# Values products on odd steps, output projection over four steps, the moved tile turned ahead of the maximum

## The chip, the core and the metric

One Trainium2 chip, one of its cores. The core has TensorE (PE in the profile; PEld is its weight load), VectorE (DVE), ScalarE (ACT), GpSimd (POOL) and SyncE (SP), which run at the same time, each in the order of its own program, and wait for one another at semaphores. The metric is the time on the device in microseconds of one call.

## What is computed

A decoder of two layers on 512 tokens (two sequences of 256) of width 512, in float32: an attention of 32 small heads, a product of two quantised operands, a feed-forward of two quantised stages, then the two attentions that the change is about, and a last feed-forward with low-rank mixtures. Cut to the two attentions, with the repetition of key heads left implicit:

```python
# first attention: 32 heads of 128, 8 key-value heads, keys from a paged cache
q = (x @ wq.T).reshape(b, l, NH, HD);  k = (x @ wk.T)...;  v = (x @ wv.T)...
q = apply_rope(q, cos, sin);           k = apply_rope(k, cos, sin)
k_full = concat([k_cache[block_idx], k]);  v_full = concat([v_cache[block_idx], v])
attn = softmax(q @ k_full.T / sqrt(HD));   x = x + (attn @ v_full) @ wo.T

# second attention: keys and values from context and tokens, 8 key-value heads
kv = concat([context, latents])
q, k, v = rms_norm(latents @ Wq), rms_norm(kv @ Wk), kv @ Wv
x = x + softmax(q @ k.T * scale) @ v @ Wo
```

## The kernel before

Nearly all products are made in three passes (`three`, L726): each float32 operand is split into a high and a low part, and the product is high x high, high x low and low x high. So every operand that comes out of PSUM or memory costs a copy (`...h`, ScalarE or POOL) and a subtraction (`...l`, VectorE or POOL) before TensorE can use it.

The two attentions (`attention`, L518; `A4` and `A5`) run over eight groups each, one group for each key-value head. A group has 16 steps (`NQT`): four query heads times four tiles of 128 tokens, 768 keys each. `body` is called for a "first" group, a loop over "mid" groups, a "last" one, and before and after them "pro" and "epi" for work that belongs to the group after or before. Each engine has its own `body` (`attn_pe` L766, `attn_act` L895, `attn_dve` L992, `attn_pool` L1121, `attn_sp` L1295), and the order in which it stands there is the order in which the engine works.

A tile t goes this way. Step t: TensorE's `scores` into one of two score banks, by the parity of t, free when the exponential of t-2 is done; VectorE's maximum (`maxes`, L1050; in the second attention also `nmx`), ScalarE's exponential (`exps`, L934). Step t+1: VectorE's reciprocal of the sum (`recip`, L1068) and POOL's product (`norm`). Then the tile is turned. An odd tile is turned by TensorE (`turn`, L871) at step t+3 (`LAG`). An even tile is turned by a trip through memory: SP's `move` (L1298) writes and reads it in another order, and VectorE finishes it with 32x32 transposes (`moved_turned`, L1072) at step t+5 (`LAG_MOVED`). Both kinds land in the same pair of banks `TP`, in turn, and from there ScalarE makes `PTh` (`turned_hi`) and VectorE `PTl` (`turned_lo`, L1082), after which the banks are free for the next tile.

Other items of work are laid on steps by `attention_plan` (L146): `q` (query head), `pv` (values product of a pair of tiles, then `oTh` on ScalarE and `oTl` on VectorE), `wo` (output projection of a tile of tokens, which VectorE adds to `X`), `kv` (keys and values of the next group), `ktr` (turn of its keys, then `KTh` and `KTl`), `ssq` (sum of squares of the queries, second attention). They share two banks `MS` in the order of the plan, one and the other in turn; an item waits (`bank_free`, L784) until the item two places before it has been read out, which for a `pv` is `oTl`. VectorE's steps are, in this order:

```python
lagged(kind, moved_turned, g, t, LAG_MOVED, by_moving)
if own:
    maxes(g, t)
...  # recip(g, t - 1)
...  # early items
lagged(kind, turned_lo, g, t, LAG, by_matmul)
lagged(kind, turned_lo, g, t, LAG_MOVED, by_moving)
...  # at VSTEP the low part of the values; then late items
```

ScalarE's are: early items, the copies `PTh`, at `VSTEP` the values' high part, the exponential, late items. TensorE's: scores, early items, the turn, late items.

Of the kernel before, what the change touches and what calls it, by code (L numbers as in the profile page):

```python
# [137 lines left out]
LAG_MOVED = 5  # L138
VSTEP = 5

# [5 lines left out]
def attention_plan(n_kv, n_ktr, kv_steps, normed):  # L146
# [4 lines left out]
    late = {s: [] for s in range(NQT)}  # L151
# [5 lines left out]
    for p in range(NQT // 2):  # L157
        s = 2 * p + LAG_MOVED + 1
        late[s % NQT].append(("pv", p, -(s // NQT)))
# [3 lines left out]
    for t in range(NT):  # L163
        late[VSTEP].append(("wo", t, -1))
    for j, s in enumerate(kv_steps):
# [14 lines left out]
def build(nc, a):  # L180
    with ExitStack() as ctx:
# [65 lines left out]
        wk4 = keep("wk4", [P, 1])  # L247
        wk5 = keep("wk5", [P, 1])
# [8 lines left out]
        XTh = keep("XTh", [P, KC, T], F32R)  # L257
# [338 lines left out]
        def cols5(t, k):  # L596
# [3 lines left out]
        A4 = attention(0, False, OwnSems(sem, "a4", False), a["wq1"], a["wkv1"], a["wo1"],  # L600
                       2, 6, 2, [8, 12], XTh, XTl, cols4, wk4)

        A5 = attention(NKV, True, OwnSems(sem, "a5", True), a["wq2"], a["wkv2"], a["wo2"],
                       12, 12, 4, [6, 8, 9, 10, 12, 13], XCh, XCl, cols5, wk5)

# [140 lines left out]
        def lagged(kind, step, g, t, lag, chosen):  # L746

            q = (t - lag) % NQT
            if not chosen(q):
                return  # L750
            if t >= lag and present(kind, 0):
                step(g, q)
            if t < lag and present(kind, -1):
                step(g - 1, q)
# [11 lines left out]
        def attn_pe(pe, A):  # L766
# [32 lines left out]
            def item(kind, u, g):  # L799
# [46 lines left out]
                else:  # L846
                    if i == 0:
                        pe.wait_ge(s.o_lo, 8 * G + 8)
                        pe.wait_ge(s.wo_split, REP * G + REP)
                    bank_free(kind, u, g)  # L850
                    three(pe, m, [(oTh[h][:, i * P:(i + 1) * P], oTl[h][:, i * P:(i + 1) * P],
# [140 lines left out]
        def attn_dve(v, A):  # L992
# [101 lines left out]
            def body(kind, g):  # L1094
                own = kind in ("first", "mid", "last")
                for t in range(NQT):
                    lagged(kind, moved_turned, g, t, LAG_MOVED, by_moving)
                    if own:
                        maxes(g, t)
                    if t == 0 and present(kind, -1):  # L1100
                        recip(g - 1, NQT - 1)
                    if own and t >= 1:
                        recip(g, t - 1)
                    for u in plan.early[t]:
                        item(kind, u, g)
                    lagged(kind, turned_lo, g, t, LAG, by_matmul)
                    lagged(kind, turned_lo, g, t, LAG_MOVED, by_moving)
                    if own and t == VSTEP:
# [12 lines left out]
        def attn_pool(pool, A):  # L1121
# [87 lines left out]
            def body(kind, g):  # L1209
# [18 lines left out]
                for t in range(1, NQT):  # L1228
# [7 lines left out]
                    if not A.normed and t == 4 and more:  # L1236
                        rotated_keys(g + 1)
                    if t in (6, 8, 9, 10):
                        split_wo(g, (6, 8, 9, 10).index(t))
                    if t in (11, 12) and more:  # L1240
                        split_wq(g + 1, t - 11)
                    if A.normed and t in (7, 9, 10, 11, 13, 14) and more:
                        rms_keys(g + 1, (7, 9, 10, 11, 13, 14).index(t))
                    if not A.normed and t == 13 and more:
# [50 lines left out]
        def attn_sp(sp, A):  # L1295
            s = A.s
# [12 lines left out]
            def body(kind, g):  # L1309
# [16 lines left out]
                if more:  # L1326
                    load_wq(sp, A, g + 1, 0)
                load_wo(sp, A, g, 2)
                move(g, 6)
                if more:  # L1330
                    load_wq(sp, A, g + 1, 1)
                load_wo(sp, A, g, 3)
                move(g, 8)
                if not more:
                    A.load_next(sp)
                move(g, 10)
                if more:
                    load_wq(sp, A, g + 1, 2)
                move(g, 12)
                move(g, 14)  # L1340
# [939 lines left out]
```

## Time and profile before

| | |
|---|---|
| Time, median of 3 runs | 1741.02 us (1740.21 to 1741.42) |
| The profiled execution's own time | 1743.7 us |
| Its span, first to last instruction | 1741.9 us |
| TensorE, busy | 1525.3 us, 88% |
| VectorE, busy | 1119.0 us, 64% |
| ScalarE, busy | 805.0 us, 46% |
| GpSimd, busy | 829.8 us, 48% |
| Mean granted TensorE clock | 0.963 |
| Chain that ended last | PE 64%, DVE 20%, issue 7%, ACT 4%, POOL 2%, DMA 1% |

Busy time is an average over stages with different limits, and a busy TensorE is not one at its peak: its matmuls overlap, and their ends are modelled. What a change is worth is read from the stage it is in: which wait there ends last. The chain is the path of work that ended last, followed back from the last instruction.

### The profile page before, as it was taken

To read this page: it belongs to the slowest core of one execution; us is meant where nothing else is said; L and a number is where in the kernel's file an instruction comes from. 1 tells how busy PE (TensorE), PEld (TensorE's weight loads), DVE (VectorE), ACT (ScalarE), POOL (GpSimd) and SP (SyncE) were. 2 spreads that over 40 slices of the span, in tenths; PEclk is the share of its full clock that TensorE was granted. 3 is DMA by queue.
4 is the path that set the end of the run, shared out by engine and by line. 5 is a ranking of instruction groups with operands and counts; after the bars stand their busy time and mean duration, and the time that the engine had idled before them with its cause. 6 is when DMAs were issued, how large, how long until landed. Compare 5 with 4: busy or idle time off the path is not lost.

```text
span 1741.9 us, 30028 instructions
## 1 busy us (share of the span) xinstructions
PE 1525.3 (88%) x9200; PEld 1332.2 (76%) x9208; DVE 1119.0 (64%) x2408; ACT 805.0 (46%) x1805; POOL 829.8 (48%) x998
## 2 busy tenths in 40 slices
PE   6898799889889898898878989899999989898968
PEld 5555587778778787787767888888888888787856
DVE  7765885766676666666664665656666575766654
ACT  3564462544454544545432454444444453544431
POOL 3576353745455454544433644545363544544430
PEclk9899999999999999999989999999999999999988
DMA  3100352333343433334331332322323232322230
GB/s 138 43 1 1 118 181 70 124 128 110 117 139 105 128 110 126 101 119 136 115 104 40 107 110 83 106 79 84 108 81 117 76 110 73 110 90 84 93 98 25
DMA packets 114455, 169.29 MB, mean 97 GB/s; under 512 B 8498, under 2 KB 74418, under 8 KB 113874
## 3 DMA queue, kind: packets, MB, share of 16 engines
q1 hardware_dynamic: 114386, 168.44, 29.5%
q8 instruction: 35, 0.57, 0.1%
q14 instruction: 34, 0.28, 0.1%
HBM read 117.03 MB, written 51.38 MB: 97 GB/s over the span
## 4 chain that ended last, share of the span: by engine, by line
PE 64%; DVE 20%; issue 7%; ACT 4%; POOL 2%; DMA 1%; DVEq 0%; ACTq 0%; another core or an unknown queue 0%; POOLq 0%; SPq 0%
PE bank L730 17%; PE bank L732 16%; PE bank L731 16%; PE bank L878 6%; DVE bank L1080 4%; DVE PTl L1089 3%; DVE negm L1057 3%; PE bank L1815 3%; POOL P L1456 2%; PE bank L1842 2%; ACT oTh L931 1%; DVE negm L1065 1%; ACT KVraw L920 1%; PE bank L1704 1%; PE bank L1769 1%
## 5 line engine op out<-in xcount | busy, mean ns | idle before, releaser
L1201 POOL TENSOR_SCALAR PR<-PR,lrec 128x768 f32<-128x768 f32 x256 | 232.4, 908 | 623.3 <-DVE lrec L1070 622.5
L965 ACT ACTIVATE PTh<-bank 128x512 fp32r<-128x512 f32 (+1 forms) x512 | 223.3, 489 | 308.7 <-PE bank L878 179.5
L1089 DVE TENSOR_TENSOR PTl<-bank,PTh 128x512 fp32r<-128x512 f32 (+1 forms) x512 | 258.4, 547 | 13.2 <-ACT PTh L965 8.9
L730 PE MATMUL bank<-PTh,Vh 128*128 128x256 f32 x768 | 230.6, 300 | 7.2 <-issue 3.3
L731 PE MATMUL bank<-PTl,Vh 128*128 128x256 f32 x768 | 223.5, 291 | 0.0
L732 PE MATMUL bank<-PTh,Vl 128*128 128x256 f32 x768 | 223.0, 290 | 0.0
L878 PE MATMUL bank<-ident,PR 128*128 128x128 f32 x768 | 118.3, 294 | 108.6 <-DVE PTl L1089 108.6
L730 PE MATMUL bank<-KTh,qTh 128*128 128x512 f32 (+1 forms) x512 | 179.2, 350 | 18.8 <-DVE KTl L1028 14.6
L878 PEld LDWEIGHTS bank<-ident,PR 128*128 128x128 f32 x768 | 90.7, 149 | 126.8 <-DVE PTl L1089 81.2
L731 PE MATMUL bank<-KTl,qTh 128*128 128x512 f32 (+1 forms) x512 | 175.6, 343 | 0.0
L732 PE MATMUL bank<-KTh,qTl 128*128 128x512 f32 (+1 forms) x512 | 173.7, 339 | 0.0
L730 PEld LDWEIGHTS bank<-PTh,Vh 128*128 128x128 f32 x768 | 154.8, 202 | 10.1 <-issue 6.9
L731 PEld LDWEIGHTS bank<-PTl,Vh 128*128 128x128 f32 x768 | 154.5, 201 | 2.3
L732 PEld LDWEIGHTS bank<-PTh,Vl 128*128 128x128 f32 x768 | 153.4, 200 | 0.0
L948 ACT ACTIVATE PR<-bank,nmx,qsc 128x768 f32<-128x768 f32 x128 | 127.4, 995 | 56.2 <-DVE nmx L1062 55.9
L1035 DVE TENSOR_TENSOR oTl<-bank,oTh 128x256 fp32r<-128x256 f32 x128 | 54.3, 425 | 134.8 <-ACT oTh L931 134.8
L1080 DVE STREAM_TRANSPOSE bank<-PD 128x512 f32<-128x512 f32 (+1 forms) x256 | 133.7, 568 | 0.9 <-DMA PD<-moved 0.8
L1065 DVE TENSOR_REDUCE negm<-bank 128x1 f32<-128x768 f32 x128 | 120.4, 940 | 19.9 <-PE bank L732 19.9
L952 ACT ACTIVATE PR<-bank,negm 128x768 f32<-128x768 f32 x128 | 115.8, 905 | 30.0 <-DVE negm L1065 30.0
L1057 DVE TENSOR_REDUCE negm<-bank 128x1 f32<-128x768 f32 x128 | 119.8, 936 | 14.3 <-PE bank L732 14.3
L1008 DVE TENSOR_TENSOR qTl<-bank,qTh 128x512 fp32r<-128x512 f32 x64 | 44.3, 692 | 125.4 <-ACT qTh L909 63.2
L730 PEld LDWEIGHTS bank<-KTh,qTh 128*128 128x128 f32 x512 | 98.1, 192 | 34.6 <-issue 19.2
(260 smaller groups left out, 3977.7 us busy)
## 6 DMA issues: line engine op xcount, KB each, us to landing
moved<-PR SPq DMA_DIRECT2D x128, 384.0 KB, 2.6
PD<-moved SPq DMA_DIRECT2D x128, 384.0 KB, 3.0
WQraw<-in_wq SPq DMA_DIRECT2D x64, 256.0 KB, 3.1
WOraw<-in_wo SPq DMA_DIRECT2D x64, 256.0 KB, 3.8
WKVraw<-in_wkv SPq DMA_DIRECT2D x16, 512.0 KB, 4.2
GUraw<-in_gu SPq DMA_DIRECT2D x8, 896.0 KB, 4.9
WDraw<-in_wd SPq DMA_DIRECT2D x7, 512.0 KB, 3.2
C2raw<-in_ctx SPq DMA_DIRECT2D x1, 2048.0 KB, 11.8
```

The costliest lines, as they stand in the source:

```text
L730: pe.matmul(out, lh, rh, start=start and i == 0, stop=False)
L731: pe.matmul(out, lh, rl, start=False, stop=False)
L732: ins = pe.matmul(out, ll, rh, start=False, stop=stop and i == n - 1)
L878: ins = pe.transpose(TP[half][:, (j - blocks[0]) * P:(j - blocks[0] + 1) * P], PR[:, t % 4, j * P:(j + 1) * P], ident[:, :])
L948: act.activation(dst, src, ACT.Exp, bias=nmx[:, t % 4:t % 4 + 1], scale=qsc[:, h % 2, qt:qt + 1], accum_out=lsum[:, t % 4:t % 4 + 1]).then ...
L952: act.activation(dst, src, ACT.Exp, bias=negm[:, t % 4:t % 4 + 1], accum_out=lsum[:, t % 4:t % 4 + 1]).then_inc(s.exp_done, 1)
L965: act.activation(PTh[:, p % 2, lo:hi, (t % 2) * P:(t % 2 + 1) * P], TP[half][:, 0:(hi - lo) * P].rearrange("p (k n) -> p k n", n=P), ACT.C ...
L1057: v.tensor_reduce(negm[:, c:c + 1], src, AX.X, ALU.max, negate=True)\
L1065: v.tensor_reduce(negm[:, c:c + 1], src, AX.X, ALU.max, negate=True)\
L1080: v.transpose(dst, src[:, :, lo:hi, :]).then_inc(s.m_turned, 1)
L1089: v.tensor_tensor(PTl[:, p % 2, lo:hi, c], TP[half][:, 0:(hi - lo) * P].rearrange("p (k n) -> p k n", n=P), PTh[:, p % 2, lo:hi, c].bitcas ...
L1201: pool.tensor_scalar(PR[:, t % 4, :], PR[:, t % 4, :], lrec[:, t % 4:t % 4 + 1], 1.0, ALU.mult, ALU.mult).then_inc(s.pn, 1)
```

## The change

The values product of a pair goes from the even step 2p+6 to the odd step 2p+7; the values' split (`VSTEP`) from step 5 to 6. The four `wo` items, all on step 5 before, go to steps 4, 5, 7 and 8, and the wait for `oTl` that stood ahead of all four is divided: `wo` 0 waits for pair 6, `wo` 2 for pair 7. The `kv` items go to steps 9 and 12 in the first attention and 8 to 13 in the second. On VectorE the reciprocal comes first in a step, then the moved tile's transposes and its `PTl`, and then the maximum. POOL's splits of `wo` and of the next group's `wq`, its `rms_keys` and two of SP's loads move to later places.

```diff
@@ -136,7 +136,8 @@
 
 LAG = 3
 LAG_MOVED = 5
-VSTEP = 5
+VSTEP = 6
+WO_STEPS = (4, 5, 7, 8)
 
 
 def by_matmul(t):
@@ -155,13 +156,13 @@
 
         early[NQT - 1 if c < 2 else 0].append(("ktr", c, int(c < 2)))
     for p in range(NQT // 2):
-        s = 2 * p + LAG_MOVED + 1
+        s = 2 * p + LAG_MOVED + 2
         late[s % NQT].append(("pv", p, -(s // NQT)))
     for h in range(REP):
         if normed:
             late[(4 * h - 1) % NQT].append(("ssq", h, int(h == 0)))
     for t in range(NT):
-        late[VSTEP].append(("wo", t, -1))
+        late[WO_STEPS[t]].append(("wo", t, -1))
     for j, s in enumerate(kv_steps):
         late[s].append(("kv", j, 1))
     order = []
@@ -598,10 +599,10 @@
 
 
         A4 = attention(0, False, OwnSems(sem, "a4", False), a["wq1"], a["wkv1"], a["wo1"],
-                       2, 6, 2, [8, 12], XTh, XTl, cols4, wk4)
+                       2, 6, 2, [9, 12], XTh, XTl, cols4, wk4)
 
         A5 = attention(NKV, True, OwnSems(sem, "a5", True), a["wq2"], a["wkv2"], a["wo2"],
-                       12, 12, 4, [6, 8, 9, 10, 12, 13], XCh, XCl, cols5, wk5)
+                       12, 12, 4, [8, 9, 10, 11, 12, 13], XCh, XCl, cols5, wk5)
 
 
         LN1, LNQ, LNF, LN4, LN5, LN6 = range(6)
@@ -845,8 +846,9 @@
                             PTl[:, i % 2, k, :]) for k in range(KT6)]).then_inc(s.pv_done, 1)
                 else:
                     if i == 0:
-                        pe.wait_ge(s.o_lo, 8 * G + 8)
                         pe.wait_ge(s.wo_split, REP * G + REP)
+                    if i % 2 == 0:
+                        pe.wait_ge(s.o_lo, 8 * G + 7 + i // 2)
                     bank_free(kind, u, g)
                     three(pe, m, [(oTh[h][:, i * P:(i + 1) * P], oTl[h][:, i * P:(i + 1) * P],
                                    WOh[h][:, :], WOl[h][:, :]) for h in range(REP)])\
@@ -1094,17 +1096,17 @@
             def body(kind, g):
                 own = kind in ("first", "mid", "last")
                 for t in range(NQT):
-                    lagged(kind, moved_turned, g, t, LAG_MOVED, by_moving)
-                    if own:
-                        maxes(g, t)
                     if t == 0 and present(kind, -1):
                         recip(g - 1, NQT - 1)
                     if own and t >= 1:
                         recip(g, t - 1)
+                    lagged(kind, moved_turned, g, t, LAG_MOVED, by_moving)
+                    lagged(kind, turned_lo, g, t, LAG_MOVED, by_moving)
+                    if own:
+                        maxes(g, t)
                     for u in plan.early[t]:
                         item(kind, u, g)
                     lagged(kind, turned_lo, g, t, LAG, by_matmul)
-                    lagged(kind, turned_lo, g, t, LAG_MOVED, by_moving)
                     if own and t == VSTEP:
                         v.wait_ge(s.v_hi, g + 1)
                         for lo, hi, src in values(A, g):
@@ -1235,12 +1237,12 @@
                         split_wq(g, (t + 5) // 4)
                     if not A.normed and t == 4 and more:
                         rotated_keys(g + 1)
-                    if t in (6, 8, 9, 10):
-                        split_wo(g, (6, 8, 9, 10).index(t))
-                    if t in (11, 12) and more:
-                        split_wq(g + 1, t - 11)
-                    if A.normed and t in (7, 9, 10, 11, 13, 14) and more:
-                        rms_keys(g + 1, (7, 9, 10, 11, 13, 14).index(t))
+                    if t in (9, 10, 12, 13):
+                        split_wo(g, (9, 10, 12, 13).index(t))
+                    if t in (11, 14) and more:
+                        split_wq(g + 1, (11, 14).index(t))
+                    if A.normed and 9 <= t <= 14 and more:
+                        rms_keys(g + 1, t - 9)
                     if not A.normed and t == 13 and more:
                         scaled_keys(g + 1)
                     if A.normed and t == 15 and more:
@@ -1325,17 +1327,17 @@
                 move(g, 4)
                 if more:
                     load_wq(sp, A, g + 1, 0)
-                load_wo(sp, A, g, 2)
                 move(g, 6)
                 if more:
                     load_wq(sp, A, g + 1, 1)
+                move(g, 8)
+                load_wo(sp, A, g, 2)
                 load_wo(sp, A, g, 3)
-                move(g, 8)
-                if not more:
-                    A.load_next(sp)
                 move(g, 10)
                 if more:
                     load_wq(sp, A, g + 1, 2)
+                else:
+                    A.load_next(sp)
                 move(g, 12)
                 move(g, 14)
```

## Rows read from the trace of the kernel before

**Rows 1.** Waits of the whole run: engine line waited for: us in total, times, longest us.

```profile
PE bank L878 <- DVE PTl L1089: 108.6, 92, 8.4
```

**Rows 2.** Windows of one group each: stretch, busy us (instructions), PEclk, DMA share, GB/s.

```profile
588.27:663.53 75.26, 66.55 (x415) 58.89 (x415) 49.67 (x101) 36.48 (x84) 38.58 (x42) 1.00 0.36 118
1408.80:1503.80 95.00, 87.05 (x574) 79.28 (x574) 60.34 (x147) 44.51 (x91) 45.46 (x56) 0.98 0.29 94
```

**Rows 3.** Waits of TensorE, 588.3 to 663.6, a group of the first attention.

```profile
PE bank L878 <- DVE PTl L1089: 6.5, 6, 1.3
PE bank L730 <- DVE KTl L1028: 4.4, 2, 2.2
```

**Rows 4.** Waits of TensorE, 1408.8 to 1503.8, a group of the second attention.

```profile
PE bank L878 <- DVE PTl L1089: 4.8, 6, 1.5
PE bank L818 <- DVE KTl L1028: 1.9, 1, 1.9
PE bank L730 <- DVE qTl L1008: 1.1, 1, 1.1
```

**Rows 5.** Timeline of TensorE, a pair of steps: start us, us, what [idle before <-releaser].

```profile
640.90 0.28 PE L730 MATMUL bank<-PTh,Vh 128*128 128x256 f32 x1
...
643.06 0.40 PE L730 MATMUL bank<-KTh,qTh 128*128 128x512 f32 x1
643.29 0.40 PE L731 MATMUL bank<-KTl,qTh 128*128 128x512 f32 x1
...
644.11 0.40 PE L730 MATMUL bank<-KTh,qTh 128*128 128x512 f32 x1
...
645.04 0.28 PE L732 MATMUL bank<-KTh,qTl 128*128 128x256 f32 x1
646.60 0.88 PE L878 MATMUL bank<-ident,PR 128*128 128x128 f32 x6 [1.28 <-DVE PTl L1089]
647.23 0.36 PE L730 MATMUL bank<-PTh,Vh 128*128 128x256 f32 x1
```

**Rows 6.** Timeline of VectorE, the same pair and the group's end.

```profile
643.67 0.42 DVE L1035 TENSOR_TENSOR oTl<-bank,oTh 128x256 fp32r<-128x256 f32 x1 [1.25 <-ACT oTh L931]
644.01 1.04 DVE L1080 STREAM_TRANSPOSE bank<-PD 128x512 f32<-128x512 f32 x2
644.96 0.92 DVE L1065 TENSOR_REDUCE negm<-bank 128x1 f32<-128x768 f32 x1
...
645.87 1.00 DVE L1089 TENSOR_TENSOR PTl<-bank,PTh 128x512 fp32r<-128x512 f32 x2
...
662.27 1.12 DVE L1028 SCALAR_TENSOR_TENSOR KTl<-bank,wk,KTh 128x384 fp32r<-128x384 f32 x2
```

**Rows 7.** Timeline of ScalarE, the same pair.

```profile
643.26 0.38 ACT L931 ACTIVATE oTh<-bank 128x256 fp32r<-128x256 f32 x1 [1.56 <-PE bank L732]
644.77 0.87 ACT L965 ACTIVATE PTh<-bank 128x512 fp32r<-128x512 f32 x2 [1.13 <-DVE bank L1080]
645.92 0.90 ACT L952 ACTIVATE PR<-bank,negm 128x768 f32<-128x768 f32 x1 [0.28 <-DVE negm L1065]
```

**Rows 8.** Timeline of TensorE at the end of the group.

```profile
660.51 0.81 PE L834 MATMUL bank<-ident,KVraw 128*128 128x128 f32 x6
663.52 0.49 PE L730 MATMUL bank<-KTh,qTh 128*128 128x512 f32 x1 [2.20 <-DVE KTl L1028]
```

**Rows 9.** Groups by line: line engine op, shapes, xcount | busy us, mean ns | idle before.

```profile
L1008 DVE TENSOR_TENSOR qTl<-bank,qTh 128x512 fp32r<-128x512 f32 x64 | 44.3, 692 | 125.4 <-ACT qTh L909 63.2 <-ACT sq L912 62.2
...
L912 ACT ACTIVATE sq<-bank 128x512 f32<-128x512 f32 x32 | 19.0, 594 | 0.0
```

**Rows 10.** Windows: a short stretch in each attention, and the one after the first.

```profile
1214.90:1217.30 2.40, 0.46 (x5) 0.32 (x3) 2.37 (x6) 2.40 (x5) 0.75 (x1) 1.00 0.00 0
1218.50:1221.90 3.40, 3.40 (x18) 3.36 (x17) 2.38 (x5) 1.38 (x3) 1.93 (x2) 0.54 0.48 152
660.80:663.40 2.60, 0.53 (x5) 0.29 (x3) 2.60 (x7) 2.36 (x5) 0.85 (x1) 1.00 0.00 0
```

## The prediction, made before the changed kernel was run

> **What bounds the kernel now.** The page says that TensorE is the busiest engine, but as an average over stages; so I asked for the waits of the whole run first. TensorE's largest is L878 (the turn of an odd tile by TensorE) on VectorE's `PTl`, 108.6 us [rows 1]. Then I cut out one group (16 steps) of each attention: 75.26 us in the first, TensorE busy in 66.55 of it, and 95.00 in the second, busy in 87.05, at TensorE clocks of 1.00 and 0.98 [rows 2]. TensorE's waits inside them are the turn on `PTl`, six times each (6.5 and 4.8 us), and once a group `KTl`, before the next scores (2.2 us; the row counts both ends of the window) or before `ssq` (1.9), with 1.1 for `qTl` in the second [rows 3, 4].
>
> Why the turn waits is seen in one pair of steps [rows 5 to 7]. Two scores run at 643.06 to 645.16 with nothing between, since values products (PV) stand on the even step. PV ended at 643.06; ScalarE made `oTh` at 643.26, VectorE `oTl` at 643.67, and only then turned the moved tile (644.01), took the maximum (644.96) and wrote `PTl` (645.87). TensorE's turn starts at 646.60, 1.44 us after the scores have issued. So the maximum stands between the moved tile and the bank that TensorE waits for. The waits' rows count from a modelled end, 645.04 + 0.28 = 645.32 here, which is 0.16 after TensorE could have issued the next (645.16). With 0.16 added to each, the turns of a group of the first attention wait 6.5 + 6 x 0.16 = 7.5 us and its end 2.2 + 0.16 = 2.4, together 9.9 [rows 3]; in the second it is 4.8 + 1.9 + 1.1 + 8 x 0.16 = 9.1, and with three gaps of 0.2 or so that have no wait of their own 9.6 [rows 4].
>
> **Sizes.** From starts in [rows 5]: scores 643.06 to 644.11, 1.05 us; PV 640.90 to 643.06, 2.15; a turn 646.60 to 647.23, 0.63. A 512-wide matmul has a pitch of 0.23, so a queries item or one `wo` (12 of them) is 2.8; a 256-wide one 0.12, so a `kv` item of the second attention (24) is 2.9. On VectorE [rows 6]: transposes to maximum 0.95, maximum 0.92, `oTl` 0.42; `PTl` 1.00. On ScalarE [rows 7]: `oTh` 0.38, the exponential 0.90, about 1.0 with its read-out, and the copy `PTh` begins 0.76 after the transposes and allows `PTl` 0.63 later. From the start of the transposes to the end of `PTl` is thus 0.76 + 0.63 + 1.00 = 2.4.
>
> **Part 1, VectorE's order.** The turn of the moved tile and its `PTl` stand ahead of the maximum. This takes the maximum out of TensorE's wait, so the turns' 7.5 and 5.8 us go. But three things move behind something. The reciprocal of step t-1 now stands ahead of the maximum of t, so each maximum waits for the exponential before it. On odd steps the maximum waits for transposes, ScalarE's copies and `PTl`, 2.4 us. And ScalarE does the exponential ahead of `oTh`. One pair of steps is then a closed loop: maximum 0.92, exponential 1.0, `oTh` 0.4, `oTl` 0.45, reciprocal and maximum 0.95, exponential 1.05, reciprocal 0.1, transposes to `PTl` 2.3 = 7.2 us, each on the one before. TensorE's own work in a pair is 2 x 1.05 + 2.15 + 0.63 = 4.9, plus 2.8 where a queries item or a `wo` stands, plus `kv`. The loop is no bound in most pairs; it makes everything that hangs on its far end late.
>
> **Part 2, PV on odd steps.** TensorE gets work between the two scores, which hides the even maximum. But now `oTl` of a PV comes at the far end of the loop, where it used to come 1.0 us after PV's end [rows 5 to 7]. If the odd scores start at x, PV ends at x+3.2. VectorE can begin the transposes when the late item of the even step is done; after a queries item `qTl` takes 0.69 [rows 9] and stands behind `qTh`, and ends at x+1.5 or later. Then `PTl` x+3.9, maximum x+4.8, exponential x+5.8, `oTh` and `oTl` x+6.7; in the second attention `nmx` and its longer exponential add 0.3, and the square ahead of `qTl` 0.5 [rows 9]. Who waits for it, found by giving the items their two banks in the new order:
> First attention: `wo` 0 at step 4, which also needs exactly this `oTl` (pair 6). At x = start of step 3 the exponential of step 2 is late, so `qTl` ends at x+2.7 and `oTl` at x+7.8, while TensorE is there at x+5.3 (0.4 of it a wait of the turn): waits 2.9. At the end of the group `ktr` 1 shares its bank with `q` 0, so it waits for `qTl` (x+2.9); then `KTh` x+4.0, `PTh` x+4.9, `PTl` x+5.65, maximum x+6.5, `KTl` x+7.0, and PV 4, now behind `ktr` in the same bank, waits for it from x+1.7: 5.3. Today that place costs 2.4: TensorE stops after 660.51 + 0.65 until 663.52, since ScalarE's copies and `KTl` (662.27) come in this order [rows 6, 8].
> Second attention: `ssq` 1 on `qTl` 0.9; `wo` 0 2.8; PV 0 on the values split, now at step 6, 0.4; `wo` 2 stands in the bank of PV 0 of the same step, 3.5 (`oTl` at x+8.0, TensorE at x+4.5); `kv` 3 stands in the bank of PV 2 of the same step, 2.7 (x+6.7 against x+4.0); the end of the group 4.7.
>
> **Part 3, `wo` over four steps.** The same 48 matmuls, 11.0 us; it takes the 12 us block out of step 5 and fills pairs up to 10.5 us, which is cover for VectorE but not for the two waits above. VectorE's four additions `X` stand one a step instead of in a row. **Part 4, POOL and SP.** The splits of `wo` go three steps later (they wait for the last `wo` of the group before), those of `wq` to 11 and 14, `rms_keys` to 9 to 14. POOL gets no more work, and is busy in 45.5 of 95 us [rows 2]; but the last `rms_keys` now stands behind a split in step 14 and may free `ktr` 0 up to 0.9 us after TensorE gets there, which the wait for `KTl` mostly hides: 0 to 0.9 a group, I take 0. SP's loads of `wo` 2 and 3 behind move 8 wait for POOL's splits of steps 9 and 10, and move 10 is due after those anyway: 0, and at most one step's delay of a transfer that has five steps.
>
> **The sum.** First attention: 9.9 go, 2.9 + 5.3 + 0.1 come, -1.6 a group; six full groups -9.6, first and last together -1. Second: 9.6 go, 15.0 come, +5.4; six groups +32.4; the last has `ssq`, both `wo` waits and the loop in pairs that are short today, +6; the first only `kv` 3 and the end, +1. Together +29. **The clock** comes on top. After a stretch with 0.46 us of work in 2.40, TensorE ran at 0.54 of its clock (mostly its 1.2 GHz level) for 3.40 us; in the first attention 0.53 of work in 2.60 is not followed by it [rows 2, 10]. I expect 42 waits of 2.5 us and more (2 a group in the first, 4 in the second, seven groups each). One fall costs nothing to 3.4/2 = 1.7 us, so all together 0 to 71; I take two of three falling, half of each inside the remaining wait: 28 x 0.85 = +24. The profiled execution took 1743.7 us (span 1741.9) and lies 2.7 above the median: 1743.7 + 29 + 24 - 2.7 = 1794.
>
> The Trainium skill, "TensorE: Matmul & The Clock Gate", section "HAM oscillation — how this bites in real kernels", states that a TensorE which is made to wait again and again between short bursts drops to its slow clock each time and pays it at every burst. The rows agree for the second attention and not for the first [rows 10]; taken at its word it speaks against this change.
>
> **Rivals.** (a) Every one of the 42 waits lets the clock fall and the whole 1.7 us is paid: 1741 + 29 + 71 = 1841. For it: the new waits are longer than any steady one now; against: the one of 2.2 us at the end of the first attention's group is not followed by a fall [rows 2, 3]. Over 1838 or so: 0.12. (The rule of the Trainium skill's page named above, if it held at each wait, would give this case.) (b) Faster: `oTl` isn't late, because pairs with a `wo` or queries item have 7.7 to 10.5 us of TensorE work against a loop of 7.2, so VectorE and ScalarE catch up before `wo` 0, `wo` 2 and `kv` 3. Then only the end of the group stays: the first attention loses 9.9 - 5.3, the second 9.6 - 4.7, about 4.7 each, x 16 = -75: 1666. It decides at `oTl` before x+4.5. Against: six operations in a row stand there. Half of this, the waits half as long, gives no change. 0.13. (c) Waits as long as laid out, no fall of the clock: 1770, the low side of my own range. (d) The two attentions cancel, or VectorE's order doesn't matter since it waits for the same scores: 1741, 0.07.
>
> **Numbers.** Forecast 1794 (1755 to 1838), 0.68; (a) 0.12; (b) 0.13; (d) 0.07. Range 1755 to 1838: its low end is half of the +29 and nothing for the clock, its high end is just short of (a). What a measurement of this kernel can tell from no change is about 0.2%, 3.5 us. Slower 0.80, same 0.05, faster 0.15.
>
> **What would show it.** Right: TensorE's wait at L878 on `PTl` falls from 108.6 to under 25 us; new waits on `oTl` of L1035 at L730 (2.5 to 3.5 us each, some 28) and on `KTl` at L730 of 4 to 5; groups of 73 to 76 and 100 to 104 us; a TensorE clock below 0.963. VectorE's wait for `oTh` of 134.8 us stays or grows. Wrong: a wait of L730 on `oTl` under 20 us in total, or second-attention groups under 95.

## The result, and the profile after

| | before | after |
|---|---|---|
| Time, median | 1741.08 us (1740.21 to 1741.42) | 1824.87 us (1824.22 to 1826.70) |
| Ratio to before, 95% interval | | 1.0487 (1.0467 to 1.0508) |
| Span of the profiled execution | 1741.9 us | 1822.7 us |
| Mean granted TensorE clock | 0.963 | 0.923 |

The change makes the kernel 83.8 us slower. It was forecast slower, at 1794 us; the time lies inside the range, 31 us above the forecast and 16 below rival (a).

The first lines of the page of the kernel after, with the engines' shares of the chain that ended last:

```profile
span 1822.7 us, 30040 instructions
...
PE 1573.3 (86%) x9208; PEld 1375.9 (75%) x9208; DVE 1113.5 (61%) x2408; ACT 792.1 (43%) x1805; POOL 829.0 (45%) x998
...
PE 51%; DVE 21%; issue 12%; ACT 11%; POOL 3%; DMA 1%; DVEq 1%; ACTq 0%; SPq 0%; POOLq 0%
```

No engine has more work. VectorE, ScalarE and GpSimd are busy for about as long as before, and TensorE is busy for 48 us longer (1525.3 before) with the same matmuls: they take longer each, at a lower granted clock. Of the 80.8 us by which the span is longer, these 48 are one part; the other is TensorE's idle time (span less busy time), 249.4 us against 216.6 before, 33 more.

The waits of the whole run after (line, waited for: us in total, times, longest):

```profile
DVE oTl L1037 <- ACT oTh L933: 211.0, 125, 4.3
...
PE bank L731 <- DVE oTl L1037: 78.5, 34, 3.2
...
PE bank L731 <- DVE KTl L1030: 55.3, 15, 4.0
...
PE bank L880 <- DVE PTl L1091: 18.1, 21, 5.2
```

The wait of the turn for `PTl`, 108.6 us before [rows 1], is 18.1. In its place TensorE waits 78.5 us for `oTl`, 2.3 us each time, and 55.3 for `KTl`, 3.7 each time. VectorE itself waits 211.0 us, standing at `oTl`, for ScalarE's `oTh`.

One middle group of the first attention and one of the second, in the windows view of the kernel after:

```profile
core 0: us, PE busy (x) PEld busy (x) DVE busy (x) ACT busy (x) POOL busy (x), PEclk, DMA share, GB/s
595.16:672.26 77.10, 69.49 (x415) 61.78 (x415) 50.17 (x100) 35.71 (x83) 38.01 (x42) 0.95 0.34 115
1361.50:1467.60 106.10, 92.24 (x573) 84.09 (x574) 58.22 (x145) 43.98 (x91) 45.49 (x56) 0.91 0.25 82
```

They were 75.26 and 95.00 us at clocks of 1.00 and 0.98 [rows 2]. So the first attention loses 1.8 us a group and the second 11.1, and in both the clock has fallen.

What a wait does is seen at step 11 of this second group, where `kv` 3 waits for the `oTl` of a PV in the same step. From the timeline (start, duration, engine, line; in brackets the idle time before it), first TensorE, which ends the PV, does a sum of squares and then stands:

```profile
1432.41 0.28 PE L733 MATMUL bank<-PTh,Vl 128*128 128x256 f32 x1
1432.54 0.95 PE L819 MATMUL bank<-onecol,sq 128*128 128x1 f32 x8
1436.20 0.58 PE L731 MATMUL bank<-WKVh,XCh 128*128 128x256 f32 x1 [2.71 <-DVE oTl L1037]
1436.58 0.41 PE L732 MATMUL bank<-WKVl,XCh 128*128 128x256 f32 x1
1436.79 0.41 PE L733 MATMUL bank<-WKVh,XCl 128*128 128x256 f32 x1
```

then VectorE in the same stretch:

```profile
1430.80 1.03 DVE L1082 STREAM_TRANSPOSE bank<-PD 128x512 f32<-128x512 f32 x2
1432.16 1.02 DVE L1091 TENSOR_TENSOR PTl<-bank,PTh 128x512 fp32r<-128x512 f32 x2 [0.34 <-ACT PTh L967]
1433.10 0.95 DVE L1059 TENSOR_REDUCE negm<-bank 128x1 f32<-128x768 f32 x1
1434.08 0.21 DVE L1064 TENSOR_SCALAR nmx<-negm,qsc 128x1 f32<-128x1 f32 x1
1435.72 0.42 DVE L1037 TENSOR_TENSOR oTl<-bank,oTh 128x256 fp32r<-128x256 f32 x1 [1.42 <-ACT oTh L933]
```

and ScalarE:

```profile
1434.33 0.99 ACT L950 ACTIVATE PR<-bank,nmx,qsc 128x768 f32<-128x768 f32 x1 [1.93 <-DVE nmx L1064]
...
1435.32 0.37 ACT L933 ACTIVATE oTh<-bank 128x256 fp32r<-128x256 f32 x1
```

PV is over at 1432.5, and ScalarE could copy it then: it is idle for the 1.93 us up to 1434.33. But in its program the exponential stands ahead of `oTh`, the exponential needs the maximum, and the maximum stands behind the transposes and `PTl`. So a copy of 0.37 us comes 2.6 us late. When TensorE resumes, its 256-wide matmuls start 0.21 us apart instead of 0.12 [rows 5]. The granted clock of that stretch, and of the PV behind the wait for `KTl` of 3.7 us at the end of the other group, in the windows view:

```profile
668.40:671.40 3.00, 2.92 (x14) 2.95 (x15) 0.46 (x1) 0.43 (x2) 0.00 (x0) 0.50 0.59 193
1436.10:1439.00 2.90, 2.80 (x13) 2.80 (x14) 0.11 (x2) 0.00 (x0) 2.42 (x3) 0.50 0.31 117
```

0.50 is the 1.2 GHz level. A wait is thus paid twice, once as a wait and once in the slower matmuls behind it.

### The profile page after: what moved, and what is told of

It reads as the page before. It is cut to its first block, busy times and chain, and to the rows that moved or that the text cites. A ratio compares the mean times of both kernels' runs of the same rounds, so it can differ in the third digit from the quotient of the medians.

```text
span 1822.7 us, 30040 instructions
## 1 busy us (share of the span) xinstructions
PE 1573.3 (86%) x9208; PEld 1375.9 (75%) x9208; DVE 1113.5 (61%) x2408; ACT 792.1 (43%) x1805; POOL 829.0 (45%) x998
## 4 chain that ended last, share of the span: by engine, by line
PE 51%; DVE 21%; issue 12%; ACT 11%; POOL 3%; DMA 1%; DVEq 1%; ACTq 0%; SPq 0%; POOLq 0%
PE bank L731 14%; PE bank L732 13%; PE bank L733 13%; DVE negm L1067 4%; ACT PTh L967 3%; DVE PTl L1091 3%; DVE bank L1082 3%; DVE negm L1059 3%; PE bank L1817 3%; PE bank L880 2%; ACT PR L954 2%; POOL P L1458 2%; PE bank L1844 2%; ACT PR L950 1%; ACT qTh L911 1%
## 5 line engine op out<-in xcount | busy, mean ns | idle before, releaser
L1091 DVE TENSOR_TENSOR PTl<-bank,PTh 128x512 fp32r<-128x512 f32 (+1 forms) x512 | 260.7, 551 | 55.3 <-ACT PTh L967 53.0
L731 PE MATMUL bank<-PTh,Vh 128*128 128x256 f32 x768 | 234.4, 305 | 63.9 <-DVE KTl L1030 53.8
L732 PE MATMUL bank<-PTl,Vh 128*128 128x256 f32 x768 | 230.5, 300 | 0.0
L733 PE MATMUL bank<-PTh,Vl 128*128 128x256 f32 x768 | 230.2, 300 | 0.0
L731 PEld LDWEIGHTS bank<-PTh,Vh 128*128 128x128 f32 x768 | 160.3, 209 | 70.2 <-issue 41.6
L1037 DVE TENSOR_TENSOR oTl<-bank,oTh 128x256 fp32r<-128x256 f32 x128 | 54.3, 424 | 211.0 <-ACT oTh L933 211.0
L954 ACT ACTIVATE PR<-bank,negm 128x768 f32<-128x768 f32 x128 | 115.6, 903 | 134.0 <-DVE negm L1067 134.0
L731 PE MATMUL bank<-WOh,oTh 128*128 128x512 f32 x256 | 116.1, 454 | 55.6 <-DVE oTl L1037 51.1
L732 PEld LDWEIGHTS bank<-PTl,Vh 128*128 128x128 f32 x768 | 161.2, 210 | 0.1
L733 PEld LDWEIGHTS bank<-PTh,Vl 128*128 128x128 f32 x768 | 161.0, 210 | 0.0
L731 PE MATMUL bank<-WKVh,XCh 128*128 128x256 f32 x384 | 116.7, 304 | 21.9 <-DVE oTl L1037 19.0
L1059 DVE TENSOR_REDUCE negm<-bank 128x1 f32<-128x768 f32 x128 | 121.1, 946 | 13.6 <-PE bank L733 13.6
L880 PE MATMUL bank<-ident,PR 128*128 128x128 f32 x768 | 108.8, 279 | 18.2 <-DVE PTl L1091 18.1
```

The source lines that it names most:

```text
L731: pe.matmul(out, lh, rh, start=start and i == 0, stop=False)
L732: pe.matmul(out, lh, rl, start=False, stop=False)
L733: ins = pe.matmul(out, ll, rh, start=False, stop=stop and i == n - 1)
L880: ins = pe.transpose(TP[half][:, (j - blocks[0]) * P:(j - blocks[0] + 1) * P], PR[:, t % 4, j * P:(j + 1) * P], ident[:, :])
L954: act.activation(dst, src, ACT.Exp, bias=negm[:, t % 4:t % 4 + 1], accum_out=lsum[:, t % 4:t % 4 + 1]).then_inc(s.exp_done, 1)
L1059: v.tensor_reduce(negm[:, c:c + 1], src, AX.X, ALU.max, negate=True)\
```

## The experiments

Four questions. Which part of the change costs: the plan (PV, `wo`, the splits) or VectorE's order? Within the order: the reciprocal ahead of the maximum, which ties each step to the exponential of the one before, or `PTl` ahead of it (the transposes stood there before the change too), which delays maximum, exponential and `oTh`? Which wait carries how much: `oTl` in steps 3, 7 and 11, or `KTl` at the end of a group? And how much of it is clock rather than waiting? All times stand beside runs of the kernel before on the same chip (1740.0 to 1740.6 us). The clock is that of the profiled execution.

| Kernel | us | ratio to before (95%) | clock |
|---|---|---|---|
| before, with the new order of VectorE alone | 1789.86 | 1.0294 (1.0256 to 1.0332) | 0.956 |
| after, with the old order (the plan alone) | 1683.54 | 0.9673 (0.9636 to 0.9711) | 0.949 |
| after, `oTh` and `oTl` first | 1705.00 | 0.9806 (0.9775 to 0.9838) | 0.952 |
| after, `KTl` first | 1775.39 | 1.0208 (1.0178 to 1.0239) | 0.951 |
| after, reciprocal behind the maximum | 1837.11 | 1.0564 (1.0526 to 1.0602) | 0.916 |
| plan alone, reciprocal ahead | 1678.44 | 0.9651 (0.9613 to 0.9689) | 0.954 |
| after, old order at step 15 only | 1781.98 | 1.0253 (1.0221 to 1.0285) | 0.940 |
| after, idle matmuls in the waits | 1755.28 | 1.0089 (1.0055 to 1.0122) | 0.972 |
| plan alone, early read-out, `rms_keys` first | 1654.21 | 0.9527 (0.9492 to 0.9562) | 0.966 |
| the last one, `KTl` ahead of the maximum | 1633.85 | 0.9395 (0.9366 to 0.9425) | 0.975 |

### The order alone, and the plan alone

The new order put into the kernel before:

```diff
                 for t in range(NQT):
-                    lagged(kind, moved_turned, g, t, LAG_MOVED, by_moving)
-                    if own:
-                        maxes(g, t)
 ...  # recip
+                    lagged(kind, moved_turned, g, t, LAG_MOVED, by_moving)
+                    lagged(kind, turned_lo, g, t, LAG_MOVED, by_moving)
+                    if own:
+                        maxes(g, t)
 ...  # early items, turned_lo of LAG
-                    lagged(kind, turned_lo, g, t, LAG_MOVED, by_moving)
```

> The kernel before with VectorE's new order alone (reciprocal, moved tile's turn and its PTl, then the maximum); the plan, POOL and SP as before. Late-oTl theory: the product of the values stays on the even step and the wo items on step 5, so nothing of a group stands behind an oTl that is late; the turn's wait on PTl shrinks from 1.44 to about 0.8, and scores wait for the exponential instead, 0.5 a pair: 1741 to 1757. Theory that VectorE's order by itself is the harm (the maximum waits 2.4 us longer on every odd step): over 1790.

Measured: 1789.86 us, 2.9% slower. My expectation missed, by 33 us from its slow end. TensorE's waits in it (before: 108.6 us for `PTl`):

```profile
PE bank L878 <- DVE PTl L1089: 75.6, 76, 6.2
PE bank L818 <- DVE KTl L1028: 28.6, 7, 4.1
PE bank L730 <- DVE KTl L1028: 27.5, 7, 4.4
PE bank L730 <- DVE oTl L1035: 23.5, 16, 1.9
```

The order takes only 33 us from the wait that it is meant for, and doubles the waits for `KTl` at the ends of the groups, from 15.2 + 13.6 = 28.8 us in the kernel before (2.2 at most [rows 3, 4]) to 56.1, some 4 each; those for `oTl` are new. The time is about that of the second theory, over 1790.

The same hunk taken back in the kernel after leaves the plan alone:

> The changed kernel with VectorE's order of before; plan, POOL and SP as changed. Late-oTl theory: oTl still stands behind maximum and exponential of the odd step, but the maximum comes 1.3 us earlier (it stands ahead of PTl), so the waits of wo 0, wo 2 and kv 3 on oTl shrink from 2.1 to 2.8 us each to about 1 to 1.5, and more TensorE time at the high clock comes back: 1755 to 1790. Theory that VectorE's order is the whole harm: 1741 or less. Theory that the plan is the whole harm: 1815 to 1825.

Measured: 1683.54 us, 3.3% faster than before, and 71 us below the range that I expected (1755 to 1790); it is what the theory of VectorE's order as the whole harm said, 1741 or less. Its waits of TensorE, and VectorE's for `oTh`:

```profile
DVE oTl L1037 <- ACT oTh L933: 84.2, 125, 3.3
...
PE bank L880 <- DVE PTl L1091: 24.8, 13, 9.4
PE bank L731 <- DVE oTl L1037: 22.7, 19, 1.8
PE bank L731 <- DVE KTl L1030: 21.4, 15, 1.8
PE bank L835 <- POOL KVraw L1186: 13.6, 8, 1.9
```

The wait of the turn is 24.8 us here, with the old order. So it is the plan that hides the maximum, and the new order adds only 24.8 - 18.1 = 6.7 us to that. That PV between two scores does it is argued from the program: `wo`, the `kv` items and GpSimd's splits move in the same plan, and no run takes them apart. What the order costs is 1824.87 - 1683.54 = 141 us in the new plan, against 1789.86 - 1740.59 = 49 in the old. The two parts aren't additive (-57 and +49 would give 1733): with PV on odd steps, `oTl` is made in just those steps in which `PTl` now stands ahead of the maximum. From the start of the transposes to the maximum it is 0.95 us before [rows 6] and 1433.10 - 1430.80 = 2.30 in the rows of the kernel after, 1.35 more; and TensorE's waits for `oTl` go from 1.2 us each (22.7 in 19) to 2.3 (78.5 in 34).

### The reciprocal, or `PTl`

In the kernel after, the reciprocal goes back behind the maximum, and `PTl` stays ahead of it:

```diff
-                    ...  # recip
                     lagged(kind, moved_turned, g, t, LAG_MOVED, by_moving)
                     lagged(kind, turned_lo, g, t, LAG_MOVED, by_moving)
                     if own:
                         maxes(g, t)
+                    ...  # recip
```

> The changed kernel with the reciprocal behind the maximum again; the moved tile's turn and PTl stay ahead of it. Theory A (PTl ahead of the maximum is the harm: behind a late item of the even step the odd chain starts at qTl, X or kss, later than the exponential that the reciprocal waits for): 1795 to 1815. Theory B (the reciprocal is the harm: it ties each maximum to the exponential before): 1700 to 1740.

And in the plan alone the reciprocal goes ahead of the transposes and the maximum, with `PTl` behind:

```diff
+                    ...  # recip
                     lagged(kind, moved_turned, g, t, LAG_MOVED, by_moving)
                     if own:
                         maxes(g, t)
-                    ...  # recip
```

> The plan of the change with VectorE's order of before (1683.5 us), and only the reciprocal put ahead of the transposes and the maximum. Theory A: 1690 to 1715. Theory B: 1770 to 1800.

Measured: 1837.11 us, 12 slower than after; and 1678.44, which can't be told from the 1683.54 of the plan alone, as their intervals overlap. Both lie outside the ranges of both theories. Theory B (1700 to 1740 and 1770 to 1800) is excluded; theory A has the smaller miss, but it expected the reciprocal's place to be worth some 6 to 31 us, in both runs the other way. The waits of TensorE in the first of the two:

```profile
PE bank L731 <- DVE oTl L1037: 77.8, 34, 3.1
PE bank L731 <- DVE KTl L1030: 55.3, 15, 4.1
PE bank L835 <- POOL KVraw L1186: 21.1, 8, 3.0
```

`oTl` and `KTl` are as in the kernel after (78.5 and 55.3), and a wait for GpSimd has grown from 5.6 to 21.1 us. So the reciprocal ahead of the maximum is in sum no cost: GpSimd's product needs it, and with it GpSimd gets to `rms_keys` sooner. The sum hides two signs: with the reciprocal behind, a middle group of the first attention is 1.9 us shorter (75.35 against 77.24, mean of six, from the starts of the scores) and one of the second 3.5 longer (109.4 against 105.9). By exclusion the order's cost is that of `PTl` ahead of the maximum; the tie of each maximum to the exponential before it carries none of it in sum.

### Which wait carries how much

`oTh` ahead of the exponential and `oTl` ahead of the maximum, in all odd steps but 15, and all else as after:

```diff
 # ScalarE
+                    for u in read_first(plan, t):   # a pv, t != 15
+                        item(kind, u, g)
                     if own:
                         exps(g, t)
 # VectorE
                     lagged(kind, turned_lo, g, t, LAG_MOVED, by_moving)
+                    for u in read_first(plan, t):
+                        item(kind, u, g)
                     if own:
                         maxes(g, t)
```

> The changed kernel, but on odd steps other than 15 the read-out of the values product (oTh on ScalarE, oTl on VectorE) stands ahead of the exponential and the maximum of the step. Late-oTl theory: oTl comes at x+4.3 in place of x+6.7 to 8 (x = start of the odd scores), the 78.5 us of waits on oTl go but for 10, and about 25 falls of the clock with them (1 us each): 1730 to 1755. Theory that the harm is in VectorE's order or in the waits for the late maximum: the maximum comes 0.4 later still, 1820 or more. Theory that the splits on POOL are late: 1820.

VectorE's early items (at step 15 `KTl`) ahead of the transposes, `PTl` and the maximum:

```diff
+                    for u in plan.early[t]:
+                        item(kind, u, g)
                     lagged(kind, moved_turned, g, t, LAG_MOVED, by_moving)
                     lagged(kind, turned_lo, g, t, LAG_MOVED, by_moving)
                     if own:
                         maxes(g, t)
-                    for u in plan.early[t]:
-                        item(kind, u, g)
```

> The changed kernel with VectorE's early items (KTl of steps 15 and 0) ahead of the moved tile and the maximum. Late-oTl theory, its term for the end of a group: values product 4 waits for KTl from x+1.7 to about x+3.5 and not x+5.5 to 7, the maximum of step 15 comes 1.2 later and takes 1 to 1.5 of it back: 2.5 us a group, 14 groups, and up to 1 us of clock each: 1775 to 1795. If the end of the group is bound by ScalarE's copies or POOL's rms_keys in place of the order on VectorE: 1815 to 1825.

And the old place of `PTl` at step 15 alone:

```diff
-                    lagged(kind, turned_lo, g, t, LAG_MOVED, by_moving)
+                    if t < NQT - 1:
+                        lagged(kind, turned_lo, g, t, LAG_MOVED, by_moving)
 ...  # maxes, early items
+                    if t == NQT - 1:
+                        lagged(kind, turned_lo, g, t, LAG_MOVED, by_moving)
```

> The changed kernel, where PTl of the moved tile stands behind the maximum and KTl at step 15 alone, as before the change; ahead of the maximum at the other steps. It tells how much of the 141 us that VectorE's order costs (1825 against 1683.5) lies at the end of a group. By the late chain: KTl no longer waits for ScalarE's PTh behind KTh and for PTl, 2.5 us of the 4 us wait go, 14 groups, and most of 14 to 20 falls of the clock with them: 1765 to 1785. If only the waits on oTl matter: over 1805.

Measured: 1705.00, 1775.39 and 1781.98 us; the first is 25 us below its range, the other two lie in theirs. TensorE's waits with `oTl` first:

```profile
PE bank L739 <- DVE KTl L1040: 55.3, 15, 4.1
...
PE bank L739 <- DVE oTl L1047: 5.5, 9, 2.4
```

with `KTl` first:

```profile
PE bank L731 <- DVE oTl L1037: 79.6, 35, 3.2
PE bank L880 <- DVE PTl L1091: 30.5, 35, 5.2
PE bank L731 <- ACT PR L954: 13.9, 12, 1.3
...
PE bank L731 <- DVE KTl L1030: 8.4, 8, 1.4
```

and with the old order at step 15:

```profile
PE bank L731 <- DVE oTl L1037: 77.5, 34, 3.2
PE bank L731 <- DVE KTl L1030: 27.4, 15, 2.1
```

Each edit takes away the wait that it is made for and leaves the other of the two as it was. The waits for `oTl` (78.5 to 5.5 us) carry 120 us of time, and those for `KTl` (55.3 to 8.4, or to 27.4) 49 and 43. With `KTl` first other waits come in their place: those for `PTl` grow from 18.1 to 30.5 us and those for the exponential (L954) from 3.7 to 13.9. Counted by TensorE's idle time, the three edits take away 73, 16 and 27 us of the 249, and give 120, 49 and 43: each gives more than the idle time it removes. The first has put more right than the old order does: 120 + 43 is more than 141, as the read-out is here earlier than in either of the two kernels. By place, then, some 43 us of the 141 lie at the end of the group and the other 98, by subtraction, elsewhere.

### How much of it is the clock

In the kernel after, TensorE gets matmuls that the result doesn't need (bf16, 512 columns, into a bank that is free just then) inside its longest waits: eight ahead of `wo` 0 in the first attention, nine ahead of `wo` 2 and of `kv` 3 in the second, twelve ahead of PV 4 at the end of each group. These are 374 matmuls in 37 waits, and nothing uses their results. I call them idle matmuls.

```diff
+            def keep_busy(out, n):
+                for j in range(n):
+                    pe.matmul(out, identb[:, :], maskb..., start=True, stop=True)
 ...  # in item
+                if own and A.normed and (what, i) in (("wo", 2), ("kv", 3)):
+                    pe.wait_ge(s.exp_done, NQT * g + {"wo": 7, "kv": 11}[what])
+                    keep_busy(SC[0][:, 0, :], 9)
+                if own and (what, i) == ("pv", 4):
+                    pe.wait_ge(s.exp_done, NQT * g + 15)
+                    keep_busy(SC[0][:, 0, :], 12)
 ...  # wo
+                    if i == 0 and own and not A.normed:
+                        bank_free(kind, u, g)
+                        keep_busy(m, 8)
```

> The changed kernel, where TensorE does 8 to 12 matmuls of 512 columns (bf16, into a bank that is free then, about 0.22 us each) inside its longest waits: ahead of wo 2, kv 3 and values product 4 in the second attention, ahead of wo 0 and values product 4 in the first. They add work that the kernel before doesn't have and take none out. If the clock's falls cost what I now count (the idle time grew by about 38 us, so some 46 of the 84 us are the clock's): 1785 to 1805, clock over 0.945. If the clock's falls are hidden in waits: 1822 to 1830 at a higher clock.

Measured: 1755.28 us, 69.6 less than after, though TensorE does more, and 30 below the range that I expected. A middle group of each attention in its windows view:

```profile
584.06:657.56 73.50, 70.02 (x435) 60.72 (x436) 50.15 (x100) 35.71 (x82) 38.06 (x42) 1.00 0.37 121
1318.37:1417.25 98.88, 91.36 (x602) 80.31 (x604) 58.19 (x146) 43.90 (x91) 45.43 (x56) 1.00 0.28 90
```

The clock is 1.00 in both (0.95 and 0.91 after), and the groups are 3.6 and 7.2 us shorter, with VectorE and ScalarE as busy as before. The end of the first of them in the timeline (some of the idle matmuls, the first matmul of PV and the first of the next scores):

```profile
652.77 1.46 PE L802 MATMUL bank<-maskb,identb 128*128 128x512 bf16 x6
...
655.33 0.35 PE L731 MATMUL bank<-PTh,Vh 128*128 128x256 f32 x1 [1.10 <-DVE KTl L1045]
...
657.55 0.40 PE L731 MATMUL bank<-KTh,qTh 128*128 128x512 f32 x1
```

against the kernel after at the same place:

```profile
668.48 0.55 PE L731 MATMUL bank<-PTh,Vh 128*128 128x256 f32 x1 [3.70 <-DVE KTl L1030]
...
672.04 0.40 PE L731 MATMUL bank<-KTh,qTh 128*128 128x512 f32 x1
```

The PV takes 2.22 us here and 3.56 there, from its first matmul to the next scores. Step by step, by the mean distance of the starts of the scores over the six middle groups, with after first: in the first attention step 4 takes 9.10 against 7.44 us and step 15 10.88 against 9.25, so 1.65 for each long wait; in the second, step 0 3.10 against 2.36, step 4 8.08 against 7.73, step 7 11.98 against 10.38, step 11 11.56 against 9.84, step 15 11.97 against 9.92, in all 6.5 a group. An estimate from TensorE's busy time agrees: it is 1583.7 us here, some 82 of them in the 374 idle matmuls (at 0.22 us each), so that the kernel's own take about 1502, where they take 1573.3 in the kernel after, 71 less. What the 70 us don't show is that every microsecond of it is clock: a step that starts earlier is also read out earlier.

### Two kernels that beat both

If an early read-out of what TensorE waits for is what counts, the plan without the order should gain further by it. In the plan alone, in steps 3, 7 and 11, `oTh` goes ahead of the exponential and `oTl` right behind the maximum; and on GpSimd `rms_keys` goes ahead of the split of `wq` in the same step (the wait for GpSimd's `KVraw`, 13.6 us, is that of L835).

```diff
+READ_FIRST = (3, 7, 11)
 # ScalarE
+                    for u in read_first(plan, t):
+                        item(kind, u, g)
                     if own:
                         exps(g, t)
 # VectorE
                     if own:
                         maxes(g, t)
+                    for u in read_first(plan, t):
+                        item(kind, u, g)
 # POOL
+                    if A.normed and 9 <= t <= 14 and more:
+                        rms_keys(g + 1, t - 9)
                     if t in (11, 14) and more:
                         split_wq(g + 1, (11, 14).index(t))
-                    if A.normed and 9 <= t <= 14 and more:
-                        rms_keys(g + 1, t - 9)
```

> The plan of the change with VectorE's order of before, and two further moves: at steps 3, 7 and 11 oTh stands ahead of the exponential and oTl right behind the maximum; on POOL rms_keys stands ahead of the split of wq in steps 11 and 14. Late-oTl theory: the 22.7 us that TensorE still waits on oTl there mostly go, and the 13.6 on POOL's keys with them, half of that given back at KTl: 1655 to 1670. If the rest of the waits only moves on to the next place: 1680 to 1685.

Then, on top of it, the reciprocal ahead of the transposes and the early items (`KTl` at step 15) between transposes and maximum:

```diff
+                    ...  # recip
                     lagged(kind, moved_turned, g, t, LAG_MOVED, by_moving)
+                    for u in plan.early[t]:
+                        item(kind, u, g)
                     if own:
                         maxes(g, t)
                     for u in read_first(plan, t):
                         item(kind, u, g)
-                    ...  # recip, early items
                     lagged(kind, turned_lo, g, t, LAG, by_matmul)
                     lagged(kind, turned_lo, g, t, LAG_MOVED, by_moving)
```

> The order of e9_otl_rms, with the reciprocal ahead of the transposes and KTl of steps 15 and 0 between the transposes and the maximum. KTl comes 0.9 us earlier for values product 4, the reciprocal gave 5 us in e7_recip_ahead: 1635 to 1652. If the maximum of step 15, now 1.1 us later, is what the next scores wait for: 1655 to 1665.

Measured: 1654.21 and 1633.85 us, 4.7% and 6.0% faster than the kernel before; both lie within 1.2 us of the fast ends of their ranges. The waits of the second one:

```profile
PE bank L891 <- DVE PTl L1104: 39.9, 34, 6.6
PE bank L742 <- DVE KTl L1043: 14.7, 15, 1.4
...
PE bank L742 <- DVE oTl L1050: 4.3, 6, 1.8
```

and its groups:

```profile
562.45:630.52 68.07, 65.83 (x417) 58.85 (x416) 49.69 (x100) 36.37 (x83) 38.13 (x42) 1.00 0.39 131
1235.85:1324.45 88.60, 84.84 (x573) 77.63 (x574) 57.53 (x146) 44.48 (x91) 45.45 (x56) 1.00 0.30 101
```

The clock is 1.00 in both, and TensorE is busy for 97% and 96% of the groups (88% and 92% before [rows 2]). The wait of the turn for `PTl` is 22 us more than in the kernel after, and the kernel is 191 us faster: the wait that the order was made for costs little beside the others.

## Why the prediction was right or wrong

**The waits** came where the prediction put them, and nearly at its sizes. The turn's wait fell to 18.1 us (forecast: under 25), VectorE's for `oTh` rose from 134.8 to 211.0. Counted from start to start as the prediction does (0.16 more each than the rows have), `wo` 0 of the first attention waits 2.9 us with the turn ahead of it (forecast 3.0), `kv` 3 2.9 us (forecast 2.7), `wo` 0 of the second attention 2.7 (2.8), `wo` 2 3.0 (3.5), the two places at the end of a group 1.4 + 3.9 = 5.3 in the first attention (5.3) and 1.0 + 4.2 in the second (4.7), GpSimd's `rms_keys` 0.8 at most (0 to 0.9). With the waits filled by idle matmuls the groups are 73.5 and 98.9 us (100.4 in two of the six, where the clock still falls in step 4), where 73.6 and 100.4 were laid out. TensorE's idle time has grown by 33 us. That is the term of +29, and the runs bear it out. The run with idle matmuls as a whole lies 14 us above the kernel before; but its clock is 0.972 and that of before 0.963, that is, 98 us at the 1.2 GHz level against 129 (twice the missing share of the span), worth up to 16 us more. So waits alone are +14 to +30 by this run, and +33 by the idle time.

**The clock** is the term that was mis-sized. The step was "I take two of three falling, half of each inside the remaining wait: 28 x 0.85 = +24". The idle matmuls give back 70 us in 37 waits, 1.9 each, where I had taken 24/42 = 0.57 and the upper bound was 1.7. Against the kernel before, which has falls of its own, the clock's part is 84 less 14 to 30, 54 to 70 us; by TensorE's busy time, with the same matmuls in both kernels, it is 48. So the term of +24 measures 48 to 70. By the granted clock, TensorE was at its lower level for (1 - 0.923) x 2 x 1822.7 = 281 us, 152 more than before. That no fall followed the wait of 2.2 us in the first attention before [rows 10] held for that wait, and I let it speak for a third of the new ones. Most of those are longer (2.5 to 4 us), but the length alone doesn't tell: the wait ahead of `wo` 0 in the first attention is 2.07 us by its row (0.40 for the turn just ahead of it), and the granted clock behind it, from 613.1 to 617.0 us, is 0.56. Nor was half of a fall hidden in a wait: PV at the end of the group takes 3.56 us against 2.22, and the next scores stand right behind it. The groups are 77 and 106 us where 73 to 76 and 100 to 104 were the marks.

The Trainium skill, "TensorE: Matmul & The Clock Gate", section "HAM oscillation — how this bites in real kernels", was set beside rival (a), with falls at every long wait. The runs agree with it at most waits: the five places that were filled are 1.6 to 2.05 us shorter each. They don't at all of them: in the second attention the wait ahead of `wo` 0, 2.5 us, is followed by a slow step in three of six groups only. Rival (a)'s 1841 is too high by 16 us: it has +71 for the clock where 48 to 70 was measured, and the kernel before is at the lower level for 129 us already.

**Which part does it** was wrong, though the sum didn't suffer from it. The prediction had the turn's wait go by Part 1, VectorE's order, and the late `oTl` come with Part 2, PV on odd steps. The plan alone shows it the other way round: it removes the turn's wait (24.8 us left) and is 57 us faster, with 22.7 us of waits for `oTl`, and the order makes these 78.5 and those for `KTl` 55.3 in place of 21.4, for 141 us. I had these two mechanisms in one sum and never asked for the time of each alone; "six operations in a row", which I held against rival (b), are in a row only by the order. The expectation for the order alone (at most 1757) missed for the same reason: the maximum of odd steps delays more than `oTl`, it delays `KTl` at step 15 too, which has its wait in the old plan as well.

**The closed loop** of 7.2 us had the reciprocal as its link from step to step. That link is real in the program, but its reversal changes nothing in the plan alone, and in the kernel after 12 us for the worse. What was right of it is the 2.4 us from transposes to the end of `PTl` ahead of the maximum (2.30 measured); but only 1.35 of them are new, as the transposes and their 0.95 us stood ahead of the maximum before.

**The rivals.** (b), that `oTl` isn't late, falls: it is, by 2.3 us on average. The plan alone comes near to it, at 1683.5 us (1666 was worked out), with 1.2 us for each wait on `oTl`. (c), no fall of the clock, falls with the windows of 0.95 and 0.91; built with the idle matmuls it gives 1755, not 1770. (d) falls.

**Still open.** How much each edit of the two fastest kernels is worth by itself, GpSimd's place above all, since they came two at a time. Nor is it shown which edit of the plan gives the 57 us, why a wait of 2.07 us is followed by a fall and one of 2.2 was not, or why the clock falls in the second attention's step 4 in some groups and not in others (8.9 us in three of the six, 7.3 in the other three).

## What to carry to other kernels

Where engines work in program order, ask of each instruction moved ahead what it pushes back, and follow that through the next engine's own order: 1.35 us more ahead of a maximum delayed an exponential, and behind that the small copy (0.37 us) that freed TensorE's bank. Read-outs that free a bank for the bounding engine go first; in the kernel after that alone gave 120 us. Try the parts of a change one by one: here one is worth -57 us and the other +141. And price a long wait of TensorE (2.1 to 4.0 us here) at its length and the slower matmuls behind it: 1.6 to 2.05 us more in this kernel.

## What was not expected of the hardware

That idle matmuls pay: 75 us of TensorE's waits for `oTl` and `KTl` (78.5 + 55.3 to 40.0 + 19.0 by the rows) were filled or gone, nothing useful was added, and the kernel became 70 us faster, at a clock of 0.972 for 0.923. And how even the price is: 1.6 to 2.05 us at each of the five places that idle matmuls were put in, whatever stood behind it (PV, `wo` or `kv`).
